# The full attention of an eight-core transformer kernel: maxima contracted over 64 rows, score pairs issued between a maximum's two halves

## What was changed

Only the first attention is touched; the causal one keeps its order. The heads of the units go 2, 0, 3, 1 in place of 0, 2, 1, 3. A maximum contracts over the 64 rows that hold its head (rows 64 to 127 for heads 2 and 3, rows 0 to 63 for heads 0 and 1). For every tile but the first of a step, in place of four maximum matmuls in a row ahead of the first pair of scores, the order is: first half of a maximum on rows 64 to 127, scores of heads 0 and 1, its second half, mix, first half of a maximum on rows 0 to 63, scores of heads 2 and 3, its second half. The first tile of a step keeps the old order.

```diff
-        A.units = [(j, qt, 2 * (qt + 1) * P if causal else SEQ) for qt in range(CH // P) for j in (0, 2, 1, 3)]
+        A.units = [(j, qt, 2 * (qt + 1) * P if causal else SEQ) for qt in range(CH // P) for j in ((0, 2, 1, 3) if causal else (2, 0, 3, 1))]
...
-                    rows = slice(0, P)
-                    queries = A.QZ[:, n % A.apart_buffers, j, qt * P:(qt + 1) * P]
+                    rows = slice(0, P) if A.causal else slice(64 * (j // 2), 64 * (j // 2) + 64)
+                    queries = A.QZ[rows, n % A.apart_buffers, j, qt * P:(qt + 1) * P]
...
-        ahead = 2 if A.causal else 4
         for n in range(len(A.steps)):
             for i in range(QT):
-                beside(ahead)
+                between = A.causal or i == 0
+                beside((2 if A.causal else 4) if between else 1)
                 if i == 0:
                     pe.wait_ge(A.ring_read, A.at_of["turn", n, None] + 1)
                 pair(n, i, 0)
-                beside(per_tile - ahead)
+                beside((per_tile - 2 if A.causal else 0) if between else 1)
                 if i > 0:
                     mix(n, i - 1)
                 elif n > 0:
                     mix(n - 1, QT - 1)
+                beside(0 if between else 1)
                 pair(n, i, 2)
+                beside(0 if between else 1)
         mix(len(A.steps) - 1, QT - 1)
```

## What the kernel has to compute

```python
# x: (4, 1024, 128) per batch; layer norm ahead of it
qkv = x @ Wqkv.T + bqkv
q, k, v = jnp.split(qkv, 3, axis=-1)          # 16 heads of 8
q = _rmsnorm(q, wq)
k = _rmsnorm(k, wk)
attn = jnp.einsum('bqhd,bkhd->bhqk', qf, kf)
attn = jax.nn.softmax(attn, axis=-1)
z = jnp.einsum('bhqk,bkhd->bqhd', attn, vf)
z = z.reshape(b, s, d)
return z @ Wo.T + bo
```

## The kernel as it stood

| | us |
|---|---|
| time, median of 2 runs | 1392.45 (1388.48 to 1396.42) |
| time of the profiled execution | 1402.97 |
| its span, slowest core | 1401.1 (cores 1374.6 to 1401.1) |
| PE busy | 1224.7 (87%) |
| VectorE busy | 998.1 (71%) |
| ScalarE busy | 821.2 (59%) |
| maxima of both attentions, L192 | 105.6 busy in matmuls of 451 ns mean |
| granted TensorE clock in the 40 slices | 7599999558999... : full from about 70 to 245 us, then half |

### Profiler output for the unedited kernel

The page is one execution under the profiler, slowest core; times in us unless marked ns, Lnnn a source line. Parts: engine busy times, 40 slices in busy tenths (PEclk is TensorE's granted clock), DMA queues, the critical chain, the costliest instruction groups (busy, mean ns, idle before and its releaser), DMA issues. The chain is left out here.

```text
span 1401.1 us, 44399 instructions; the slowest of 8 cores (1374.6 to 1401.1 us)
## 1 busy us (share of the span) xinstructions
PE 1224.7 (87%) x18357; PEld 873.6 (62%) x18357; DVE 998.1 (71%) x1456; ACT 821.2 (59%) x1608; POOL 691.7 (49%) x767
## 2 busy tenths in 40 slices
PE   6899999857889999999999999999999986899743
PEld 4543333224777877878787877887788874455422
DVE  2877777037878888888888988888888842655236
ACT  3466666524666677666676766776666652154412
POOL 2323440027766777677767766776666623200012
PEclk7599999558999999999999999999999995599855
DMA  2000000042242223222332332343222210000000
GB/s 61 0 1 0 1 0 1 0 127 81 79 100 71 77 78 102 70 78 78 101 81 78 98 81 79 85 104 77 63 63 63 63 33 23 1 0 1 1 0 8
DMA packets 44760, 73.96 MB, mean 53 GB/s; under 512 B 10624, under 2 KB 12544, under 8 KB 44432
## 3 DMA queue, kind: packets, MB, share of 16 engines
q1 hardware_dynamic: 43936, 70.33, 18.9%
q0 software_dynamic: 192, 0.59, 0.2%
q10 hardware_dynamic: 432, 0.20, 0.1%
HBM read 20.49 MB, written 0.26 MB: 15 GB/s over the span
## 5 line engine op out<-in xcount | busy, mean ns | idle before, releaser
L306 ACT ACTIVATE att_PT<-att_pS 128x512 f32<-128x512 f32 (+3 forms) x384 | 187.1, 543 | 158.2 <-PE att_pS L254 82.6
L339 DVE TENSOR_REDUCE att_neg_wide<-att_pM 128x1 f32<-128x1024 f32 (+3 forms) x192 | 203.4, 1086 | 71.1 <-PE att_pM L195 38.7
L1598 POOL TENSOR_TENSOR lw_cos_p<-lw_cos_p,lt_rn 128x1024 f32<-128x1024 f32 x96 | 182.7, 1903 | 6.9
L1411 ACT ACTIVATE lt_sq<-lt_pP 128x512 f32<-128x512 f32 x192 | 112.2, 596 | 66.6 <-PE lt_pP L1239 63.1
L1237 PE MATMUL lt_pP<-lw_w_hi,lt_x_hi 128*128 128x512 f32 x288 | 139.4, 484 | 12.3 <-POOL lt_x_lo L1613 6.4
L1574 POOL TENSOR_TENSOR lw_cos_p<-lw_cos_p,lw_sin_p 128x512 f32<-128x512 f32 x96 | 122.7, 1278 | 42.2 <-DVE lw_sin_p L1682 42.2
L1682 DVE TENSOR_TENSOR lw_cos_p<-lt_pP,lt_tab 128x512 f32<-128x512 f32 x192 | 131.4, 684 | 9.3 <-ACT lt_sq L1411 7.9
L1682 DVE TENSOR_TENSOR lw_sin_p<-lt_pP,lt_tab 128x512 f32<-128x512 f32 x192 | 128.7, 670 | 1.4
L1575 POOL TENSOR_TENSOR lw_cos_p<-lw_cos_p,lw_sin_p 128x512 f32<-128x512 f32 x96 | 122.5, 1276 | 0.0
L1238 PE MATMUL lt_pP<-lw_w_lo,lt_x_hi 128*128 128x512 f32 x288 | 115.3, 400 | 2.1 <-issue 2.1
L192 PE MATMUL att_pM<-att_KS,att_QZ 128*128 128x512 f32 (+1 forms) x296 | 105.6, 451 | 12.1 <-DVE att_QZ L357 7.2
(11 more groups left out here) (306 smaller groups left out, 2643.4 us busy)
## 6 DMA issues: line engine op xcount, KB each, us to landing
lw_v_t<-lw_v_sb SPq DMA_DIRECT2D x288, 128.0 KB, 2.4
lw_v_t<-lw_v_sb SPq DMA_DIRECT2D x192, 64.0 KB, 2.0
lw_stage<-l_wqkv SPq DMA_DIRECT2D x30, 256.0 KB, 2.8
lw_w_o<-l_wo SPq DMA_DIRECT2D x6, 512.0 KB, 5.0
lw_w<-l_w SPq DMA_DIRECT2D x6, 341.0 KB, 4.9
lw_w<-l_w SPq DMA_DIRECT2D x6, 192.0 KB, 7.5
lw_cos_p<-l_wqkv SPq DMA_DIRECT2D x4, 256.0 KB, 4.0
lw_rotary<-c_rotary SPq DMA_DIRECT2D x1, 1024.0 KB, 9.5
```

What stands on the lines that cost most here:

```text
L306: act.activation(A.PT[:, GRP * (i % 2) + h, c0:CH], A.pS[s % 3][:, c0:CH], ACT.Exp).then_inc(A.exps, 1)
L339: dve.tensor_reduce(heads[:, n % 2, qt, j, STACK:STACK + 1], A.pM[at % 2][:, :, :].rearrange("p k n -> p (k n)")[:, 0:width], AX.X, ALU.ma ...
L1411: act.activation(sq[:, side, 8 * half:8 * half + 8, :].rearrange("p h n -> p (h n)"), pP[half][:, :], ACT.Square).then_inc(squared, 1)
L1598: pool.tensor_tensor(cp, cp, bcast_last(rn[:, side], LD), ALU.mult).then_inc(scaled[side], 1)
```

## Forecast, written ahead of the run

TensorE's program order was taken to bound the kernel; of at most 0.31 us a tile over 49 tiles (15 us), 0.15 to 0.25 us a tile is given back, leaving 3 to 8 us gain: 1387 us, range 1370 to 1440 us.

## On the chip

The kernel now needs 10.5% more time.

| | before | after |
|---|---|---|
| time, median | 1400.71 us | 1546.27 us |
| ratio, 95% interval | | 1.105 (1.100 to 1.110) |
| span of the profiled execution (page) | 1401.1 us | 1537.6 us (cores 1523.7 to 1538.0) |
| local layers begin (their first instruction) | 297.5 us | 444.7 us |

The kernel is slower by a tenth. On core 7 the first attention alone ends 444.7 - 297.5 = 147 us later, which is all of it and a little more.

What follows compares the result with a forecast made beforehand.

Steps and rivals of the forecast that it cites:

- What bounds the kernel: First attention: TensorE's program order sets 2.98 us a tile of keys; VectorE needs only 2.35 us of that.
- Maxima beside score pairs: First attention's tiles: three or four maximum matmuls run beside scores on the other 64 rows, saving TensorE 0.6 to 0.9 us.
- The estimate of 0.15 to 0.25 us given back: Per tile: cost of maximum halves standing directly ahead of the second score pair and of the mix.
- The forecast tile of 2.85 us: One tile of keys in the new order at kept clock, against 2.98 us before; a gain of 3 to 8 us.
- floor of 2.67 us: Tile of scores, exponentials and mix after the maxima have ended, at full clock; leaves at most 0.31 us a tile.
- the 15 us that were called the most: Upper limit of the gain: at most 0.31 us on each of 49 tiles in seven steps with maxima.
- the rival: Clock falls in the whole loop of maxima: 49 tiles lose 1.1 to 1.3 us each, about 1450 us; one chance in four.
- the kept clock: Likeliest case: TensorE's clock stays up in the loop of maxima, with a small gain, 1387 us.
- the bare loop at half clock: Loop after the last maximum with the clock at 0.50: 4.06 us a tile, used to price the clock's fall.
- the count of columns: Ground for the clock's chance: the new loop has all the maximum's columns, on half the rows and partly beside scores.

## Looking back

### Why the prediction was wrong

**The measured outcome and its main cause.** The forecast was 1387 us, with the clock kept and a small gain. The kernel went from 1400.7 to 1546.3 us, ratio 1.105 (1.100 to 1.110), mainly because TensorE's granted clock stayed at 0.50 (1.2 GHz) through the whole loop of the first attention, where it had been 1.00 (2.4 GHz) from about 72 to 250 us on core 7. A tile in the new order takes 5.51 us, against 2.98 us before; at full clock the same order would take about 3.46 us, read from a run in which every mix was issued twice and the clock was partly back (4.31 us less the 0.85 us of the second mix). Over a whole step of eight tiles, the first one and those with transposes among them, it is 47.79 us after (85.00 to 132.79), 25.70 us before (115.82 to 141.52) and about 30.8 us for the new order at full clock. So of the 22.1 us that a step grew, 17.0 us are the clock and 5.1 us the order; of the 147 us by which the stage grew over its seven steps with maxima, that is an estimated 113 us for the clock and 34 us for the order.

**What bounds the kernel: right.** TensorE's program order was said to bound it, with VectorE at 2.35 us a tile just under. Both other engines now simply wait: ScalarE 189 us and VectorE 172 us for TensorE's scores and maxima between 90 and 400 us.

**Maxima beside score pairs: wrong, the first step that failed.** The prediction let three or four maximum matmuls run at the same time as scores on the other 64 rows, and took 0.6 to 0.9 us of TensorE's work off a tile. The trace after shows a maximum at 75.85 us and the pair beside it at 76.57 us: each alone, five slots of 0.72 to 0.75 us a tile. Disjoint rows were not enough; the two had to fall into the same height. With maxima on 32 rows, in the same order, maximum and pair started 0.01 us apart and a tile fell from 5.51 to 4.07 us at the same half clock. Two maxima of 64 rows on different halves did share a slot (77.30 to 78.02 us). The Trainium skill has this under "TensorEngine Tiling (Array Packing)", Key Properties: "Changing tiling mode (not just tile) drains the TensorE". The traces agree: a matmul alone between two changes of height takes a slot of 0.43 us at full and 0.72 us at half clock, where one more maximum in a row of its own height takes 0.23 and 0.43 us. By that rule the gain of overlap was not to be had: the new order changes the height six times a tile (mix, 64, 32, 64, 32, 64, mix), the old one four times.

**The estimate of 0.15 to 0.25 us given back: too small.** It was the only charge for a single matmul standing ahead of a pair. With the new order and all 128 rows a tile took 3.47 us at full clock, 0.49 us more than before, and the kernel was slower by 3.4% (2.8 to 4.1%), a part of it by a clock that rose at 88 us or later. The forecast tile of 2.85 us was never near in the new order. Its floor of 2.67 us, the bare loop without maxima, was right: with 64 rows and the old order some tiles took 2.66 us, but a whole step took 25.10 us in place of 25.70, about 4 us of the 15 us that were called the most.

**The clock: named as the rival, but put below the kept clock, and priced too low.** The forecast gave the fall one chance in four and 1450 us. It priced the bare loop at half clock, 4.06 us a tile, as if the maxima were still hidden in it; since they weren't, a tile was 5.51 us and the time nearly 100 us more. The chance leant on the count of columns, which the change leaves alone, and saw that they lie on half the rows; it did not see the separate slots, which make a tile 5.51 us long. Neither half of the change does it alone: 64 rows in the old order ran at full clock (it rose at 75 to 104 us, against 68 to 82 us before; ratio 1.000, 0.997 to 1.002), and 128 rows in the new order ran mostly at full clock (clock 0.93 to 1.00 on core 0 from 90 to 165 us). Both together never left half clock in this loop, on any core.

**That the clock answers to the work in the loop is shown, not only argued.** With every mix issued twice, and nothing else changed, the clock was 0.97, 0.73 and 1.00 on core 7 in three stretches of 50 us from 90 us on (0.97, 0.53 and 0.57 on core 0), and the kernel took 1516.6 us, ratio 1.080 (1.073 to 1.087): faster than the changed kernel, with more to do. "TensorE: Matmul & The Clock Gate" of the Trainium skill, What's actually happening, says that "the default state is throttled, and activity releases the throttle". The traces agree: the added work raised the clock.

**The rows in use count, and not only the time of a tile.** In one and the same new order, maxima on 128 rows took 5.91 us a tile at half clock and the clock rose, at 88 to 95 us on seven cores. Maxima on 32 rows share slots with the pairs and took 4.07 us a tile, the same columns in less time, and yet the clock stayed at 0.50 past the last maximum on every core. The order counts as well: at 64 rows the clock rose in the old order, from tiles of 4.47 us, and not in the new one, with 5.51 us.

**What stays open.** How much of the half clock each of the two accounts for at 64 rows, and why the clock came back only in stretches when every mix was issued twice.

### What to carry to other kernels

Matmuls on disjoint rows ran together here only when they fell into the same height: two of 64 rows, or one of 32 with pairs of 26, but not 64 with 26; put matmuls of one height in a row and charge every change of height (here about 0.2 us at full clock and 0.3 us at half). Packing onto fewer rows can cost the full clock even where it does overlap. Before thinning TensorE's work in a loop at full clock, price the case in which the clock goes to half for the whole new loop, with everything that the new order no longer hides. A sign that this has happened is that more work makes the kernel faster.

### What the runs showed that was not expected

- The busy share doesn't tell the clock apart. TensorE was recorded busy for 24.73 of 25 us at half clock after the change and for 24.50 of 25 us (90 to 115 us) at full clock before it. The granted clock has to be read by itself.
- A change of height costs time that doesn't double when the clock halves. A matmul alone between two changes takes 0.43 us at full clock and 0.72 us at half. Four maxima on 128 rows in a row take 1.13 us at full (149.86 to 150.99, core 7 before) and 2.01 us at half clock (76.99 to 79.00, core 0 before), so one more in the row takes 0.23 and 0.43 us. By the difference, an estimate, the change itself adds 0.20 us at full and 0.29 us at half clock, where a mix goes from 1.00 to 1.86 us.
- Maxima on 64 rows in the old order gave tiles of 2.66 and 3.04 us at full clock against 2.98, and yet no time. A whole step gained 0.6 us, and on core 4, the slowest, the clock was still 0.50 from 80 to 90 us, where the same core of the kernel before had 0.92.
